# Two cross-attention layers on eight cores: the order of each engine given as a written list, with new loads, constants and weight levels

## The chip, the cores and the metric

The kernel runs on the 8 cores of one Trainium2 chip, one program on all of them, with no exchange between cores. The metric is the device time in microseconds of the slowest core. Core c computes batch c // 2 and one half (256) of its 512 rows; the other half it needs only as keys and values.

## The reference, cut to what matters

Two layers act on x (4 x 512 x 256, fp32). The first layer (its tasks are named `a`) is cross-attention to a context (4 x 64 x 192) followed by an MLP:

```python
xn = layernorm(x, ln1_w, ln1_b); yn = layernorm(y, ln2_w, ln2_b)
q = xn @ Wq; k, v = split(yn @ Wkv)                  # 16 heads of 16
x = x + (softmax(q k^T * scale) v @ Wproj + bproj)
x = x + (gelu(layernorm(x) @ W1 + b1) @ W2 + b2)
```

The second layer (`b`) quantises each of its ten weights first, and the result depends on the whole weight's extremes:

```python
delta = (max(w) - min(w)) / 255; zp = round(-min(w) / delta)
wq = clip(round(w / delta) + zp, 0, 255); w = (wq - zp) * delta
x = self_attn(layernorm(x), q1, k1, v1, o1) + x
x = cross_attn(layernorm(x), context, q2, k2, v2, o2) + x
x = (hidden * gelu_tanh(gate)) @ ff2 + b2 + x        # hidden, gate = layernorm(x) @ ff1 + b1
```

## The kernel before, in words

A core holds all its rows as two batches of 256 (b = 0, its own, and b = 1, written with a prime in the new lists), each in two tiles of 128 rows. Both batches pass the first layer; the second layer is done for b = 0, with keys and values of both. Weights, 10 MB in all, are loaded once by SyncE's DMA queue (lines 856 to 881).

The work is a graph of several hundred tasks (`graph`, line 170 on). A task is named by its step: `ln` (statistics of a norm on VectorE, 1/std on GpSimd), `lz` (normalise), `lt` (transpose on TensorE, gain and bias at the eviction), `lh` and `ll` (split into a high and a low part for one-pass matmuls), `lb` (GpSimd adds the next bias to x). Cross-attention is `q`, `max` (scores, reduced to row maxima by VectorE), `neg` (the negated maxima, transposed to rows; high and low part), `kq` and `exp` (scores again, transposed, with the maxima added by a small matmul with the matrix `sel`; ScalarE's exponential), `val`, `out1` to `out3`. `xa` is the first layer's, `xb` the second's; `sa` is self-attention, whose maxima are added into `q_stack` by `nstack`. The MLPs are `mlp0`/`down0` and `mlp1`/`down1`; `whi`, `wlo`, `hhi` and `hlo` split weights and hidden values.

Quantisation: `stats` takes a maximum and a minimum over each of 20 blocks of 512 columns (lines 1659, 1660); `ext`, `spread` and `scal` turn them into each weight's step and limits, for the eight small weights first and for ff1 and ff2 later. Then each of 20 blocks goes through three engines: ScalarE multiplies by 1/delta (`scaled`, line 1387), VectorE adds 1.5 x 2^23 and clips above (`round`, line 1676), GpSimd subtracts it again (`int`, line 957). For ff2, VectorE does it in two passes (lines 1670, 1672). q1 and k1 have no `int`; ScalarE subtracts while it writes their widened copies (`wide`, line 1379).

The order. `order` (line 497) is a list scheduler: it walks the graph with a duration for each task and takes on each engine the most urgent of the tasks that can start, where urgency is the longest path to the end, changed by hand-set amounts (`FAVOR`, `BEHIND`, `LATE`, `LATEST`). It also assigns the 8 PSUM banks and puts `warm` tasks, matmuls of the identity (line 1023), into TensorE's gaps. The result is a fixed list for each engine, which executes it strictly in that order and waits on semaphores at each task's inputs. VectorE's constants (`mask`, `sel`, `section`, `units`) are set ahead of its list (lines 1446 to 1468). `load_of` and `LOADS1` give the blocks in which the second layer's weights arrive (`w1_0`: q1, k1; `w1_1`: v1, o1; `w1_2`: k2, v2; `w1_3`: q2, o2; `w1_4`, `w1_5`: ff1; `w1_6`: ff2); the DMAs go out in the order x0, ctx, vec, kv, q, x1, proj, rows, w1_0 to w1_3, w1, w2, w1_4 to w1_6.

## Time and profile before

| | |
|---|---|
| median of 3 runs | 177.45 us (177.35 to 184.21) |
| profiled execution, span of the slowest core | 175.6 us |
| spans of the eight cores | 173.0 to 175.6 us |
| busy: TensorE, VectorE, ScalarE, GpSimd | 150.4, 128.5, 100.3, 71.1 us |
| DMA | 10.17 MB, nearly all in the first 36 us |

The span runs from the first to the last instruction of one core in one execution; the median is that of the whole device time of the runs. Of the profiled execution the page gives the span, and not a device time of its own. Busy times add up the instructions of an engine; TensorE's include the fill matmuls (27.2 us in 152 instructions, which overlap each other).

### The profile page before, as it was taken

The page shows a single profiled execution, that of the slowest core. Times are in us where ns is not written, and L with a number is a line of the kernel's source. Part 1 is how long each engine was busy: PE and PEld are TensorE (multiplying, and loading weights), DVE is VectorE, ACT ScalarE, POOL GpSimd, SP SyncE. Part 2 cuts the span into 40 slices and gives each one's busy share as a digit, 9 for nine tenths or more (in the row PEclk, how much of TensorE's full clock was granted, in tenths as well). Part 3 has the DMA queues.
Part 4 walks back from the last instruction along what each step waited for, and adds up shares of the span by engine and source line. Part 5 has one row for each costly group of instructions (what it writes and reads, how often), then busy time and mean ns, then how long its engine had stood idle before and what let it go on. Part 6 is the DMA issues. An engine that isn't in the chain of part 4 may idle for free. (4 is left out here: it accounts for less than half of the span.)

```text
span 175.6 us, 3520 instructions; the slowest of 8 cores (173.0 to 175.6 us)
## 1 busy us (share of the span) xinstructions
PE 150.4 (86%) x1278; PEld 124.4 (71%) x1278; DVE 128.5 (73%) x283; ACT 100.3 (57%) x187; POOL 71.1 (41%) x128
## 2 busy tenths in 40 slices
PE   5796299976899889999969999858949999999991
PEld 5784067654599889999868865534738867789991
DVE  6523996999999985338997898999977450475761
ACT  3233027714878978999886768978321336413950
POOL 4307309832388667898500002589505100051000
PEclk9999956999999999999987999999999999999999
DMA  4899999800000000000000000000000000000001
GB/s 91 174 322 274 326 343 347 310 26 0 7 0 0 4 0 0 0 4 0 0 6 0 0 0 4 0 4 0 0 2 4 0 0 4 0 4 0 2 0 60
DMA packets 3024, 10.17 MB, mean 58 GB/s; under 512 B 448, under 2 KB 1344, under 8 KB 2368
## 3 DMA queue, kind: packets, MB, share of 16 engines
q1 hardware_dynamic: 3008, 9.95, 18.4%
q8 instruction: 10, 0.16, 0.4%
q14 instruction: 6, 0.05, 0.1%
HBM read 9.69 MB, written 0.26 MB: 57 GB/s over the span
## 5 line engine op out<-in xcount | busy, mean ns | idle before, releaser
L1023 PE MATMUL banks<-ident 128*128 128x128 f32 x152 | 27.2, 317 | 4.3 <-DVE negmax_xa L1561 2.6
L1023 PEld LDWEIGHTS banks<-ident 128*128 128x128 f32 x152 | 22.9, 220 | 8.3 <-DVE negmax_xa L1561 3.4
L957 POOL TENSOR_TENSOR ints<-raw,magic 128x512 fp32r<-128x512 f32 x14 | 16.0, 1166 | 25.5 <-DVE raw L1676 25.5
L1555 DVE TENSOR_REDUCE negmax_of<-banks 128x4 f32<-128x1024 f32 x16 | 19.2, 1217 | 1.9 <-PE banks L1118 1.9
L910 POOL TENSOR_SCALAR vareps<-meanvar 128x2 f32<-128x2 f32 (+1 forms) x10 | 2.2, 221 | 41.1 <-DVE meanvar L1511 41.1
L1410 ACT ACTIVATE probs<-banks 128x1024 f32<-128x1024 f32 x16 | 15.4, 1027 | 4.2 <-PE banks L1159 4.2
L1659 DVE TENSOR_REDUCE ext<-raw 128x1 f32<-128x512 f32 (+1 forms) x20 | 13.4, 671 | 2.5 <-DMA raw<-in_w_dram 2.5
L1660 DVE TENSOR_REDUCE ext<-raw 128x1 f32<-128x512 f32 (+1 forms) x20 | 13.5, 674 | 0.0
L944 POOL TENSOR_TENSOR w_lo<-w,w_hi 128x512 fp32r<-128x512 f32 x8 | 10.0, 1277 | 7.6 <-ACT w_hi L1311 7.5
L935 POOL TENSOR_TENSOR xs<-xs,rows 128x256 f32<-128x256 f32 x16 | 11.6, 740 | 2.6 <-DMA rows<-in_rows_dram 1.1
L1676 DVE TENSOR_SCALAR raw<-raw,qs 128x512 f32<-128x512 f32 x16 | 12.2, 801 | 0.1
L950 POOL TENSOR_TENSOR hid_lo<-hid,hid_hi 128x256 fp32r<-128x256 f32 x16 | 11.7, 759 | 0.0
L1387 ACT ACTIVATE raw<-raw,qs 128x512 f32<-128x512 f32 x16 | 10.6, 712 | 0.3 <-POOL qs L1006 0.3
L1013 PE MATMUL banks<-hi_b,wide_k 128*128 128x256 f32 x32 | 8.7, 305 | 1.6 <-issue 1.6
L1013 PE MATMUL banks<-hi_a,w_hi 128*128 128x256 f32 x32 | 9.3, 290 | 0.7 <-issue 0.7
L1159 PE MATMUL banks<-q_stack,k_stack 64*128 64x256 f32 x64 | 7.1, 313 | 2.9 <-DVE negmax_of L1555 1.8
L1263 PE MATMUL banks<-w_hi,hid_hi 128*128 128x256 f32 x32 | 9.6, 300 | 0.0
L1159 PEld LDWEIGHTS banks<-q_stack,k_stack 64*128 64x128 f32 x64 | 4.7, 185 | 6.3 <-issue 4.8
L1337 ACT ACTIVATE full_b<-banks,vec 128x256 f32<-128x256 f32 (+1 forms) x8 | 3.9, 509 | 9.2 <-PE banks L1072 9.2
L1013 PE MATMUL banks<-hi_a,w_lo 128*128 128x256 f32 x32 | 9.1, 283 | 0.0
L1013 PE MATMUL banks<-lo_a,w_hi 128*128 128x256 f32 x32 | 9.1, 283 | 0.0
L1263 PE MATMUL banks<-w_hi,hid_lo 128*128 128x256 f32 x32 | 9.0, 283 | 0.0
(219 smaller groups left out, 434.9 us busy)
## 6 DMA issues: line engine op xcount, KB each, us to landing
raw<-in_w_dram SPq DMA_DIRECT2D x3, 1024.0 KB, 23.9
raw<-in_w_dram SPq DMA_DIRECT2D x4, 512.0 KB, 12.7
w<-in_w_dram SPq DMA_DIRECT2D x2, 1024.0 KB, 17.8
rows<-in_rows_dram SPq DMA_DIRECT2D x1, 640.0 KB, 10.3
xs<-in_x_dram SPq DMA_DIRECT2D x2, 256.0 KB, 5.3
w<-in_w_dram SPq DMA_DIRECT2D x1, 512.0 KB, 6.6
w<-in_w_dram SPq DMA_DIRECT2D x2, 256.0 KB, 7.6
out_dram<-xs SPq DMA_DIRECT2D x2, 128.0 KB, 2.1
```

What stands on the lines that cost most here:

```text
L935: nc.gpsimd.tensor_tensor(xs[:, T * b + t, :], xs[:, T * b + t, :], rows[:, r, :], ALU.add).then_inc(S(f"biased{b}"), 1)
L950: nc.gpsimd.tensor_tensor(hid0_lo[b][:, m, :], hid0[b][:, m, :], hid0_hi[b][:, m, :].bitcast(F32), ALU.subtract).then_inc(S("hid0_lo"), 1)
L957: nc.gpsimd.tensor_tensor(ints1[:, o:o + ROUND], raw1[:, o:o + ROUND], magic[:, 1:2].broadcast_to([128, ROUND]), ALU.add).then_inc(S("inte ...
L1013: last = nc.tensor.matmul(out_, lhs, rhs, start=(i == 0), stop=(i == len(pairs) - 1))
L1023: nc.tensor.matmul(o[:, 0:WARM_N], ident[:], ident[:, 0:WARM_N], start=True, stop=True)
L1159: mm = nc.tensor.matmul(o[:, par, h2 * Q:h2 * Q + Q], k_stack[r:r + ST, hp, kt * 128:kt * 128 + 128], q_stack[r:r + ST, hp, :], start=True ...
L1263: mm = nc.tensor.matmul(o[:, t * D:t * D + D], lhs, rhs, start=(m == 0 and t == 0 and i == 0), stop=(m == M - 1 and i == 2), skip_group_ch ...
L1410: nc.scalar.activation(dst, o, ACT.Exp, scale=SCALE).then_inc(release(key), 1)
L1555: nc.vector.tensor_reduce(negmax_of[:, g, t, 4 * qd:4 * qd + 4].rearrange("p (h par) -> p par h", par=2), o.rearrange("p par (h k) -> p pa ...
L1659: nc.vector.tensor_reduce(ext[0:p_, c_max:c_max + 1], raw, AX.X, ALU.max).then_inc(S(which), 1)
L1660: nc.vector.tensor_reduce(ext[0:p_, c_min:c_min + 1], raw, AX.X, ALU.min, negate=True).then_inc(S(which), 1)
L1676: nc.vector.tensor_scalar(raw1[:, o:o + ROUND], raw1[:, o:o + ROUND], MAGIC, qs[:, 4, i:i + 1], ALU.add, ALU.min).then_inc(S("rounded"), 1)
```

## The change

- `order` no longer chooses. It takes the head of a written list for each of TensorE, ScalarE, VectorE and GpSimd (`SEQUENCE`), and walks them only to place banks and fill matmuls. The durations that it walks with are partly new (`US`), and it models a lock between VectorE and GpSimd (`SHARED`, `held`). Fill matmuls are planned with `WARM_SHARE` 0.85 for 0.95 and `WARM_LEAST` 0.45 for 0.55.
- Loads: Wkv becomes `k0` and `v0`, 96 partitions each; ctx, k0 and v0 are issued on ScalarE's queue ahead of its list; SyncE issues x0, vec, q, x1, proj and then the rest in the order w1_2, rows, w1_0, w2, w1_3, w1, w1_1, w1_6, w1_4, w1_5.
- Levels: `level` (ScalarE) writes w/delta as int16, `int` (GpSimd) clips it on both sides into the weight's place, for all 20 blocks. `round` is gone. The int16 blocks lie in the space of k0, v0, q and proj, so `level` waits for the last readers of those; eight places serve twenty blocks. The first gelu of the last MLP waits for all 20 `int`.
- `neg` of the cross-attentions is one reduction on VectorE in place of four instructions; ScalarE's copy of the transposed maxima keeps the high part, and a new `nlow` on VectorE adds the low part.
- Statistics are single tasks for maximum and minimum; constants are tasks of their lists (`set:mask`, `set:sel`, `set:section`, `set:vx`, `set:neg`); `lb` of split norms waits for the last low part; `table:tanh` comes after the second cross-attention's `val`; `nstack` is ScalarE's for quad 0 alone (before: 0, 1, 2).

```diff
-BY_ACT = ["out2:xa", "lt:a1", "lt:b1", "q:xb"]
+BY_ACT = ["lt:b1", "out2:xa"]
...
-EARLY = {"xa": 3, "xb": 3}
-
-NEG_BY_ACT = (0, 1, 2)
+EARLY = {"xa": 2, "xb": 1}
+
+NEG_BY_ACT = (0,)
...
     for n, (i, a) in enumerate(ROUNDS):
-        add(ACT_, f"scaled:{n}", 0, act_us(ROUND, 1) + 0.045, [ready])
-        rounds[QN[i]] = add(DVE_, f"round:{n}", 0, 0.4, [(ACT_, f"scaled:{n}", 0)], behind=after)
+        add(ACT_, f"level:{n}", 0, act_us(ROUND, 1) + 0.045, [ready] + home_free(n),
+            behind=[(ACT_, f"level:{n - 1}", 0)] if n else [])
+        rounds[QN[i]] = add(POOL_, f"int:{n}", 0, 1.1, [(ACT_, f"level:{n}", 0)],
+                            behind=[(POOL_, f"int:{n - 1}", 0)] if n else [])
...
+    DVE_: """
+        set:sel ln:a1:0 ctxz ln:a1:1 ctxa set:mask lz:a1:0 set:section lt:a1:0 ln:a1:0' ln:a1:1' ck:xa q:xa:0 lz:a1:0'
+        max:xa:1:0 max:xa:1:1 max:xa:0:0 max:xa:0:1 lt:a1:0' neg:xa:0 stats:4:1 stats:5:0 stats:1:1 nlow:xa:0 stats:0:1
...
+    POOL_: """
...
+        int:7 lb:b1:0' int:8 int:9 int:10 set:neg int:11 ln:b2:0 ln:b2:1 lb:b2:0 int:12 int:13 int:14 int:15 int:16
+        lb:b2:1 int:17 ln:b3:0 ln:b3:1 lb:b3:0 int:18 int:19 lb:b3:1
+    """,
...
-                    pool.wait_ge(S("rounded"), int(rest[0]) + 1)
-                    nc.gpsimd.tensor_tensor(ints1[:, o:o + ROUND], raw1[:, o:o + ROUND], magic[:, 1:2].broadcast_to([128, ROUND]),
-                                            ALU.add).then_inc(S("integers"), 1)
+                    pool.wait_ge(S("leveled"), int(rest[0]) + 1)
+                    nc.gpsimd.tensor_scalar(ints1[:, o:o + ROUND], levels(int(rest[0])), qs[:, 4, i:i + 1], qs[:, 3, i:i + 1],
+                                            ALU.min, ALU.max).then_inc(S("integers"), 1)
...
         def _(act):
+            for i in range(2):
+                act.dma_start(ctx_rows[i * NK:i * NK + NK, :], ctx_in).then_inc(S("ctx_loaded"), 16)
+            for what in ("k0", "v0"):
+                o, n = OFF0[what], W0[what][0] * W0[what][1]
+                act.dma_start(w0[0:CK, o:o + n], w0_in[0:CK, o:o + n]).then_inc(S(f"{what}_loaded"), 16)
...
+                    nc.scalar.mul(levels(n), raw1[:, o:o + ROUND], qs[:, 1, i:i + 1]).then_inc(S("leveled"), 1)
...
+                    if gate_index[key] == 0:
+                        act.wait_ge(S("integers"), ints_to[QN[-1]])
...
+                elif name == "nlow":
+                    nc.vector.scalar_tensor_tensor(out=nt, in0=o[:, 0:w], scalar=lower[:, 1:2], in1=nt, op0=ALU.mult,
+                                                   op1=ALU.add).then_inc(release((f"neg:{inst}:{c}", b)), 1)
...
-                    dve.wait_ge(S("scaled"), scaled_index[f"scaled:{rest[0]}", 0] + 1)
-                    nc.vector.tensor_scalar(raw1[:, o:o + ROUND], raw1[:, o:o + ROUND], MAGIC, qs[:, 4, i:i + 1], ALU.add,
-                                            ALU.min).then_inc(S("rounded"), 1)
```

In the written lists the other steps that the prediction speaks of stand so. TensorE: `... ck:xa q:xa:0 max:xa:1:0 max:xa:1:1 max:xa:0:0 max:xa:0:1 lt:a1:0' kq:xa:0:1:0 cv:xa ...`, later `... k:sa:1 k:sa:2 k:sa:3 q:sa:1 k:sa:0 q:sa:0 q:sa:2 max:sa:0:1:0 ...`. VectorE's tasks up to the third norm's low parts (`ll:a3:0`) include 16 `stats` halves. ScalarE, at the second cross-attention's end: `... val:xb:0:1 val:xb:1:1 out2:xb:0 table:tanh out2:xb:1 ...`.

## Rows read from the trace of the kernel before

**Rows 1.** Spans and clocks of the cores, the profiled one.

```profile
core 5: 175.6 us, clock 0.971
```

**Rows 2.** Busy time by stretch: window, length, engines' busy us (instructions), clock, DMA share, GB/s.

```profile
0.00:47.91 47.91, 36.60 (x256) 27.05 (x257) 36.11 (x96) 19.13 (x38) 20.73 (x37) 0.93 0.66 203
47.91:81.88 33.97, 32.76 (x262) 31.77 (x263) 24.70 (x56) 29.16 (x57) 26.74 (x64) 1.00 0.00 1
81.88:128.97 47.09, 40.67 (x394) 30.22 (x393) 44.02 (x66) 35.01 (x50) 17.68 (x16) 0.96 0.00 1
128.97:175.60 46.63, 40.38 (x368) 35.35 (x368) 23.68 (x69) 17.05 (x44) 5.98 (x12) 1.00 0.02 7
```

**Rows 3.** Timeline, VectorE, first leg: start, us, engine, line, out<-in, [idle before <-releaser].

```profile
11.81 0.43 DVE L1509 BATCH_NORM_STATS2 six<-xs 128x6 f32<-128x256 f32 x1 [3.06 <-DMA xs<-in_x_dram]
...
14.79 0.42 DVE L1547 COPY qx_xa<-banks 128x256 f32<-128x256 f32 x1
17.71 0.69 DVE L1659 TENSOR_REDUCE ext<-raw 128x1 f32<-128x512 f32 x1 [2.50 <-DMA raw<-in_w_dram]
...
22.79 0.25 DVE L1598 CAST neghl_xa<-negmax_xa 128x16 fp32r<-128x16 f32 x2 [0.23 <-DVE negmax_xa L1561]
```

**Rows 4.** Timeline, TensorE, first batch's queries and scores.

```profile
11.61 1.89 PE L1013 MATMUL banks<-full_a,w 128*128 128x256 f32 x8
...
15.74 2.00 PE L1131 MATMUL banks<-kcb_xa,qx_xa 64*128 64x256 f32 x16
```

**Rows 5.** Busy time by stretch, two microseconds of the first leg.

```profile
24.00:26.00 2.00, 2.00 (x10) 1.49 (x12) 2.00 (x4) 0.93 (x3) 0.00 (x0) 0.50 0.99 348
```

**Rows 6.** Groups by line: count | busy us, mean ns | idle before.

```profile
L957 POOL TENSOR_TENSOR ints<-raw,magic 128x512 fp32r<-128x512 f32 x14 | 16.0, 1166 | 25.5 <-DVE raw L1676 25.5
L1659 DVE TENSOR_REDUCE ext<-raw 128x1 f32<-128x512 f32 (+1 forms) x20 | 13.4, 671 | 2.5 <-DMA raw<-in_w_dram 2.5
L1676 DVE TENSOR_SCALAR raw<-raw,qs 128x512 f32<-128x512 f32 x16 | 12.2, 801 | 0.1
L935 POOL TENSOR_TENSOR xs<-xs,rows 128x256 f32<-128x256 f32 x16 | 11.6, 740 | 2.6 <-DMA rows<-in_rows_dram 1.1 <-DVE rowz_b L1516 0.9 <-DVE rowz_a L1516 0.6
L1387 ACT ACTIVATE raw<-raw,qs 128x512 f32<-128x512 f32 x16 | 10.6, 712 | 0.3 <-POOL qs L1006 0.3
L1395 ACT CAST q_stack<-banks 2x512 fp32r<-2x512 f32 x6 | 3.4, 573 | 0.0
L1672 DVE TENSOR_SCALAR ints<-raw,qs 128x512 fp32r<-128x512 f32 x4 | 2.6, 651 | 0.1
```

**Rows 7.** Timeline, VectorE and TensorE, third leg.

```profile
111.14 3.23 DVE L1676 TENSOR_SCALAR raw<-raw,qs 128x512 f32<-128x512 f32 x4
...
118.47 0.68 DVE L1585 TENSOR_TENSOR q_stack<-banks,q_stack 128x512 fp32r<-128x512 f32 x1
...
116.64 0.66 PE L1141 MATMUL banks<-ident,neg_cols 128*128 128x128 f32 x4 [0.25 <-DVE neg_cols L1577]
...
125.54 1.04 PE L1222 MATMUL banks<-ident,o_sa 128*128 128x128 f32 x8
```

**Rows 8.** Timeline, SyncE's DMA issues.

```profile
3.95 0.43 SPq L865 DMA_DIRECT2D xs<-in_x_dram  x1
```

**Rows 9.** Chain that ended last (start, us, what), and ScalarE's first gelu of the last MLP.

```profile
148.15 1.28 ACT L1306
...
160.13 7.90 PE banks L1013 x64
168.03 3.85 PE banks L1287 x32
...
161.36 0.56 ACT L1435 ACTIVATE hid<-banks,vec,qs 128x256 f32<-128x256 f32 x1 [1.93 <-PE banks L1013]
```

**Rows 10.** Timeline, VectorE, two pairs of row normalisations.

```profile
43.19 0.73 DVE L1516 TENSOR_SCALAR rowz_a<-xs,meanvar,rstd 128x256 f32<-128x256 f32 x2
...
59.87 1.71 DVE L1516 TENSOR_SCALAR rowz_a<-xs,meanvar,rstd 128x256 f32<-128x256 f32 x2
```

453 lines of the change are left out of this document (256 added, 197 removed).

## The prediction

> **What bounds the kernel now.** I read the spans of the cores first. The profiled core needs 175.6 us between its first and last instruction [rows 1], 1.85 us less than the median of 177.45 us of the runs. I cannot tell which of the three runs was profiled, so the sum is made in the span, and 1.85 us go on top at the end. Then I cut the span at three events and asked for the busy time of each stretch [rows 2]: leg A (0 to 47.91) ends at the first up-projection matmul of the first MLP, leg B (to 81.88) at VectorE's first row maximum of self-attention, leg C (to 128.97) at its first normalisation of the self-attention output, leg D is the rest. No engine bounds all four. In B TensorE is busy 32.76 of 33.97 us; in C VectorE is busy 44.02 of 47.09; in A no engine reaches 37 of 47.91, and in D only TensorE passes half. A and D are chains of waits, B is TensorE, C is VectorE.
>
> The reader then looks at the waits in A. VectorE stands idle 3.06 us for x1, then 2.50 us for the first block of the second layer's weights, although the scores of the first batch are being written from 15.74 on [rows 3, 4]: a statistic of weights is ahead of the maxima in its queue. The negated maxima come only at 22.79. TensorE has nothing to do meanwhile, and at 24 to 26 its granted clock is 0.50, the 1.2 GHz level [rows 5]. In C the same is seen with another operation: four roundings of weights, 3.23 us, stand between two maxima at 111.14; more of them keep VectorE until 118.47 from an addition whose operand TensorE has written by 117.3, and which ScalarE's exponentials wait for; and still more keep it from the transposed output, which TensorE begins at 125.54, until leg C's end at 128.97 [rows 6, 7].
>
> **The change, leg by leg.** Durations are those of the rows; a handover between engines is taken at 0.1 us.
>
> Leg A. The new vector order has the four maxima in a row and no statistic before them. The value product now follows the query product, and the vector half of the queries precedes the second batch's normalisation; so the scores, written from 15.74 now, start about 12.8. I get there from the query product: 1.89 us [rows 4], begun near 10.0 instead of 11.61, copied by 12.4. Four maxima at 0.6 us and their packing end at about 16.5 instead of 23.3. Two things give part of it back. Splitting the maxima into high and low part takes one vector reduction instead of four instructions, but now needs a second one, `nlow`, after ScalarE's copy: no row has it; its bounds are 0 (hidden) and the 0.42 us of a 128x256 copy out of PSUM [rows 3], taken whole, plus two handovers, in each of four places. And `stats:1:1` stands before the first `nlow`; it needs a block that lands at 17.7 now, and that has some 0.4 MB more ahead of it in the new load list. I put `nlow` at 18.9 and the exponentials at 19.2; now they start near 26.5. Second, 28 half statistics lie before the first up-projection now, and 16 in the new order: 12 x 0.67 us, issued every 0.6, are 7.1 us off VectorE [rows 6]. Walked on through both batches (each engine strictly in its new order) this puts the first up-projection at 39. I add 1.5 us, half of what the clock costs now: 0.93 mean over 47.91 us is 3.4 us [rows 2]. Leg A: 40.5, with bounds 37.5 (clock held) and 47.9 (nothing gained).
>
> One wait in this walk is new. The vector queue now has the second batch's norm statistics ahead of the key copy and the first batch's queries, so x1's landing (11.81 now) is on the path. SyncE issues x1 at 3.95 [rows 3, 8]; with ctx, k0 and v0 issued by ScalarE, three issues fewer are ahead of it on SyncE and I take 10.5. The Trainium skill, "DMA: Bandwidth & Descriptors", section "Issuing engines are not separate DMA queues", says that transfers of all engines interleave on the same 16 DMA engines, so a second issuing engine saves only issue time; by it only the roughly 0.13 MB that the cut key and value loads no longer move would count, x1 would land near 11.3, and leg A would be 0.8 us longer. ScalarE's four issues lie before anything it has to do, at no cost as long as the context norm is not ready before 7.
>
> Leg B. Output transposes and projection of the second batch leave it for A (about 3.2 us of TensorE); three more of the twelve query and key products enter it, each of eight matmuls at 7.90/64 = 0.123 us [rows 9], 2.9 us. TensorE's idle 1.2 us and part of its fill matmuls can go; GpSimd, 26.74 us busy now [rows 2], is close behind and can stall the down-projection. Leg B: 32, bounds 30.5 and 36.
>
> Leg C. The roundings vanish from VectorE: 12.2 us in sixteen, 5.3 in ff2's eight (2.6 for the second of each pair, as much for the first), 17.5 in all [rows 6]. On the path they cost: 3.2 us between two maxima, about 1.2 before the addition at 118.47, and 2.85 before 128.97, since transposes begun at 125.54 could be used at 126.1 [rows 7]. Three query and key evictions already done in B take 2.0 us more. 47.09 - 3.2 - 1.2 - 2.85 - 2.0 = 37.8. ScalarE is the next in line: 35.01 us now, plus six more level writes than now in this leg at 0.62 (0.71 of one with its overlap [rows 6]), less two `nstack` of 2 x 0.573 that go to VectorE [rows 6] and three evictions, 4.3 together, is 34.4. I take 38.5, bounds 35.5 and 43.
>
> Leg D. The table load, 1.28 us [rows 9], now stands in front of the copies that the chain needs; behind them it costs 0.2: -1.1. Set 0 is normalised, projected and reduced before set 1 instead of both together, 2 us by the walk, and its output goes ahead likewise, 0.5; -2.5. Against it +0.6 for `nlow`, and the port: GpSimd has `int:12` to `int:17` beside the second cross-attention. A pair of row normalisations takes 0.73 us at 43.19 and 1.71 at 59.87, where an integer pass runs on GpSimd [rows 10]; the difference is about one such pass. I take +0.4. The skill's "SBUF — State Buffer", section "SBUF: two separate sides", says that the shared port pair goes to one of the two for the whole instruction and the other is blocked; by it the one normalisation exposed there would wait out a full pass, 1.17 us [rows 6], and leg D would be 0.8 longer. Then there is a wait that the new graph does not have but the code has: the first gelu waits for all twenty integer passes. GpSimd's last are `lb:b3:0`, which waits for the last low part, then `int:18`, `int:19`: 0.74 + 2 x 1.17 after 160.0 is 163.1, against the first gelu's 161.36 now [rows 9]. ScalarE's eight gelus and casts then take 7.2 us at 0.9 each instead of 8.3 with pauses, and the down-projection, 3.85 us behind the 7.90 [rows 9], waits at most 0.5. Leg D: 44, bounds 42.5 and 48.
>
> The integer pass itself (int16 in, two pointer operands) is in no row. Bounds: 0.6 us, as quick as a 128x512 statistic, and 3.5, three times the nearest row, the old pass of 1.17, which I take.
>
> Sum: 40.5 + 32 + 38.5 + 44 = 155.0, plus 2.4 for some fifty handovers taken 0.05 too short, 157.4 of span, plus 1.85: 159.2, say 159.
>
> **Rivals.**
> 1. *Leg A does not move.* Deferred statistics, loads in a new order and ScalarE's weight casts ahead of the second batch's exponentials hold the first up-projection at 46 or later; B stays at 34. For it: DMA is busy for two thirds of leg A [rows 2]. Against it: the 2.50 us stall is in a queue order that is gone. C and D alone give 8.6 + 2.6 = 11.2: 177.45 - 11.2 = 166, up to 173 with half of C.
> 2. *The integer pass is slow.* At 3.5 us `int:8` to `int:10` end 7 us later and hold `set:neg`, thus the first `neg:sa`; in the tail the gate on `int:19` adds 2 x 2.3 and the delayed third norm some 3. 159 + 15 = 174, no change. Below 2 us it costs under 1.
> 3. *Slower: the clock falls in B.* The fill matmuls are planned thinner (a least share of 0.45 instead of 0.55). Rows show 0.50 after a stretch with almost no matmuls [rows 5]. In B and C TensorE has 73 us of work; at half clock each microsecond costs one more. From 18 us at that level the gain is gone, from 22 the kernel is slower by 2%; a whole leg B so gives 159 + 31 = 190. Against it: TensorE is fed more densely than before, and B has 1.00 now.
> 4. *The change does not do what it says:* an order written out is only as good as the durations it was found with. If waits eat the gain in each leg, 174 to 181.
>
> **How the numbers follow.** Forecast (152 to 165) 0.60; rival 1 (165 to 173.9) 0.20; rivals 2 and 4 (within 2% of 177.45, 173.9 to 181.0) 0.12; rival 3, 0.05; better than 152, if C reaches ScalarE's bound and the clock holds, 0.03. Two per cent is about what a measurement of this kernel tells from no change. Faster 0.83, same 0.12, slower 0.05. All four lower bounds at once give 146 + 1.85 = 148; three of them met by two thirds give 151, the low end. The range reaches up to 170, beyond which a third of rival 1 lies: some 0.75 to 0.8 of the chances.
>
> **What would show it.** First up-projection near 40 instead of 47.91, no statistic before the first four maxima, exponentials from 19 to 20 (leg A right). First self-attention maximum near 73; first normalisation of its output near 111, with VectorE idle in between and ScalarE the busiest (leg C right). GpSimd's integer pass at or under 1.2 us. First gelu of the last MLP held by GpSimd by 1 to 2 us. Wrong: a granted clock under 0.9 in B; x1 landing after 11; a DMA as releaser of a vector instruction for more than 2 us; ScalarE waiting for GpSimd's integers before 150.

## The result, and the profile after

The changed kernel takes 157.68 us (median, 155.57 to 170.15), the kernel before beside it 177.4; the ratio is 0.879 with an interval of 0.872 to 0.886, so it is 12% faster. The same code run again among the experiments gave 156.23 us and 0.8775 [0.8713, 0.8837]; the experiments are read against that. The predicted 159 and the range of 151 to 170 hold. Two of the four runs, 158.97 and 170.15 us, had cores with a lower granted clock, and every ratio in this document is taken over the runs without such cores. The profiled run took 155.57 us, 153.8 of them between the first and the last instruction.

The page of the changed kernel: busy time by engine, then the busy share and the granted clock in 40 slices of the span, and the chain that ended last.

```profile
span 153.8 us, 3589 instructions; the slowest of 8 cores (152.6 to 153.8 us)
...
PE 146.1 (95%) x1300; PEld 123.1 (80%) x1300; DVE 115.2 (75%) x259; ACT 97.7 (64%) x185; POOL 69.7 (45%) x132
...
PE   5989999999999999999999989999999999999990
...
DVE  5658979999999998969999998971056752772772
ACT  2131159981786859999998999999811266434840
POOL 7302425495498989966777800000003960127000
PEclk9999999999999999999999999999999999999999
...
PE 69%; POOL 11%; DVE 8%; DMA 6%; issue 2%; ACTq 1%; ACT 1%; DVEq 0%; POOLq 0%
```

The reader is to see the clock row: full speed in every slice, where rows 2 had means of 0.93 in leg A and 0.96 in leg C. TensorE's 95% contains 27.5 us of fill matmuls (the group on identity, below), so it is not a bound by itself. The four legs, cut at the same events as in rows 2, in the same columns:

```profile
0.00:40.40 40.40, 37.92 (x304) 30.64 (x304) 32.86 (x87) 18.73 (x37) 18.01 (x33) 1.00 0.78 238
40.40:73.63 33.23, 32.85 (x266) 31.72 (x266) 30.82 (x66) 27.34 (x56) 28.53 (x67) 1.00 0.01 2
73.63:112.09 38.46, 37.89 (x378) 27.34 (x378) 27.95 (x42) 34.86 (x50) 11.32 (x15) 1.00 0.01 2
112.09:153.80 41.71, 37.48 (x358) 33.37 (x356) 23.54 (x66) 16.78 (x44) 11.88 (x20) 1.00 0.02 8
```

| leg | before | predicted | after |
|---|---|---|---|
| A | 47.91 | 40.5 | 40.53 |
| B | 33.97 | 32 | 33.10 |
| C | 47.09 | 38.5 | 38.46 |
| D | 46.63 | 44 | 41.71 |

(The windows cut A at 40.40, its event is at 40.53.) B and C come out equal to within 0.1 us on all eight cores, here and in the repeat, D within 0.35 us. A varies by 1.5 us from core to core (39.2 to 40.7 us in these two runs, means 39.9 and 40.0), and in three later runs whose edits leave leg A alone it is 39.4 to 43.1 us, with means of 40.4 to 40.6. So an edit that touches only B, C or D can be read from its leg on eight cores far more finely than from the time of the program, and the experiments are read so. An edit of leg A needs the mean of the eight cores, and even that moves by some 0.7 us without an edit.

Groups by line of the changed kernel:

```profile
L1070 PE MATMUL banks<-ident 128*128 128x128 f32 x174 | 27.5, 302 | 1.6 <-POOL ident L941 1.6
...
L1630 DVE TENSOR_REDUCE negmax_of<-banks 128x4 f32<-128x1024 f32 x16 | 19.2, 1221 | 0.5 <-PE banks L1165 0.2
...
L1476 ACT ACTIVATE probs<-banks 128x1024 f32<-128x1024 f32 x16 | 15.6, 1026 | 0.4 <-PE banks L1206 0.2
...
L1004 POOL TENSOR_SCALAR ints<-lev_kv,qs 128x512 fp32r<-128x512 int16 x12 | 9.2, 771 | 0.8 <-ACT lev_kv L1453 0.8
```

VectorE's maxima and ScalarE's exponentials of self-attention stand idle 0.5 and 0.4 us in all. The integer pass takes 0.77 us, against 1.17 for the old one [rows 6]: my taken value was the old pass.

The first batch of leg A and the handing over of C to D, from the timeline:

```profile
9.72 0.80 ACT L1369 ACTIVATE ctx_t_xa<-banks,vec 96x128 f32<-96x128 f32 x2 [5.20 <-PE banks L1080]
...
10.92 1.08 PE L1060 MATMUL banks<-ctx_t_xa,w 96*128 96x64 f32 x8 [0.65 <-DMA w<-in_w_dram]
...
12.00 0.43 DVE L1584 BATCH_NORM_STATS2 six<-xs 128x6 f32<-128x256 f32 x1 [1.06 <-DMA xs<-in_x_dram]
...
15.13 2.48 DVE L1636 TENSOR_REDUCE negmax_xa<-banks 128x8 f32<-128x512 f32 x4
17.98 0.21 DVE L1671 TENSOR_REDUCE neghl_xa<-negmax_xa 128x64 f32<-128x64 f32 x1
...
20.28 0.69 DVE L1741 TENSOR_REDUCE ext<-raw 128x1 f32<-128x512 f32 x1 [0.91 <-DMA raw<-in_w_dram]
20.88 0.47 DVE L1679 SCALAR_TENSOR_TENSOR neg_t_xa<-banks,lower,neg_t_xa 128x256 fp32r<-128x256 f32 x1
...
21.84 1.08 ACT L1476 ACTIVATE xprobs_xa<-banks 128x512 f32<-128x512 f32 x2
...
112.09 0.26 DVE L1685 RECIPROCAL rsum_sa<-banks 128x16 f32<-128x16 f32 x1 [7.22 <-PE banks L1269]
```

The four maxima run in a row, 2.48 us, with no statistic before them, and their packing is done at 18.2 (16.5 was predicted; before, the first of its four instructions began at 22.79 [rows 3]). x1 lands at 12.00 on this core, which I had listed as a sign of a wrong step (10.5 was taken, "after 11" was wrong). Over the eight cores it lands at 9.8 to 12.4 us, 11.1 in the mean, and VectorE waits for it on four of them; in the kernel before it was 10.2 to 12.9, 12.0 in the mean. The exponentials begin at 21.84, not between 19 and 20. The last row is the sign for leg C: VectorE now waits 7.22 us for the transposed output, which hangs on ScalarE's exponentials.

### The profile page after: what moved, and what is told of

It reads as the page before. It is cut to its first block, busy times and chain, and to the rows that moved or that the text cites. A ratio compares the mean times of both kernels' runs of the same rounds, so it can differ in the third digit from the quotient of the medians.

```text
span 153.8 us, 3589 instructions; the slowest of 8 cores (152.6 to 153.8 us)
## 1 busy us (share of the span) xinstructions
PE 146.1 (95%) x1300; PEld 123.1 (80%) x1300; DVE 115.2 (75%) x259; ACT 97.7 (64%) x185; POOL 69.7 (45%) x132
## 4 chain that ended last, share of the span: by engine, by line
PE 69%; POOL 11%; DVE 8%; DMA 6%; issue 2%; ACTq 1%; ACT 1%; DVEq 0%; POOLq 0%
PE banks L1060 22%; PE banks L1070 7%; DMA w<-in_w_dram 6%; PE banks L1244 5%; POOL hid_lo L997 5%; PE banks L1231 5%; PE banks L1165 4%; PE banks L1206 4%; PE banks L1178 4%; PE banks L1310 3%; PE banks L1334 3%; PE banks L1119 3%; PE banks L1259 2%; PE banks L1269 2%; PE banks L1278 2%
## 5 line engine op out<-in xcount | busy, mean ns | idle before, releaser
L1070 PE MATMUL banks<-ident 128*128 128x128 f32 x174 | 27.5, 302 | 1.6 <-POOL ident L941 1.6
L1070 PEld LDWEIGHTS banks<-ident 128*128 128x128 f32 x174 | 24.3, 211 | 3.6 <-POOL ident L941 1.6
L1630 DVE TENSOR_REDUCE negmax_of<-banks 128x4 f32<-128x1024 f32 x16 | 19.2, 1221 | 0.5 <-PE banks L1165 0.2
L1741 DVE TENSOR_REDUCE ext<-raw 128x1 f32<-128x512 f32 (+1 forms) x20 | 13.2, 671 | 0.9 <-DMA raw<-in_w_dram 0.9
L1739 DVE TENSOR_REDUCE ext<-raw 128x1 f32<-128x512 f32 (+1 forms) x20 | 12.9, 670 | 0.0
L1453 ACT ACTIVATE lev_kv<-raw,qs 128x512 int16<-128x512 f32 x12 | 8.4, 717 | 2.1 <-POOL qs L1053 2.0
L1004 POOL TENSOR_SCALAR ints<-lev_kv,qs 128x512 fp32r<-128x512 int16 x12 | 9.2, 771 | 0.8 <-ACT lev_kv L1453 0.8
L1310 PE MATMUL banks<-w_lo,hid_hi 128*128 128x256 f32 x32 | 9.0, 283 | 0.0
L1492 ACT ACTIVATE hid<-banks,vec 128x256 f32<-128x256 f32 x16 | 7.2, 472 | 2.8 <-PE banks L1060 2.8
L1244 PE MATMUL banks<-probs,vx 128*32 128x256 f32 x128 | 9.0, 387 | 0.0
L1060 PE MATMUL banks<-hi_b,wide_k 128*128 128x256 f32 x32 | 8.1, 292 | 0.0
## 6 DMA issues: line engine op xcount, KB each, us to landing
rows<-in_rows_dram SPq DMA_DIRECT2D x1, 640.0 KB, 13.7
```

The costliest lines, as they stand in the source:

```text
L1004: nc.gpsimd.tensor_scalar(ints1[:, o:o + ROUND], levels(int(rest[0])), qs[:, 4, i:i + 1], qs[:, 3, i:i + 1], ALU.min, ALU.max).then_inc(S( ...
L1060: last = nc.tensor.matmul(out_, lhs, rhs, start=(i == 0), stop=(i == len(pairs) - 1))
L1070: nc.tensor.matmul(o[:, 0:WARM_N], ident[:], ident[:, 0:WARM_N], start=True, stop=True)
L1244: mm = nc.tensor.matmul(bank(pv)[VW * j:VW * j + VW, 0:Q], vx[:, kt, h * VS:h * VS + VW], probs[:, (KT * qd + kt) % NP, j % 2 * 2 + j // 2 ...
L1310: mm = nc.tensor.matmul(o[:, t * D:t * D + D], lhs, rhs, start=(m == 0 and t == 0 and i == 0), stop=(m == M - 1 and i == 2), skip_group_ch ...
L1630: nc.vector.tensor_reduce(negmax_of[:, g, t, 4 * qd:4 * qd + 4].rearrange("p (h par) -> p par h", par=2), o.rearrange("p par (h k) -> p pa ...
```

## The experiments

Before the first four, my theory was that both halves of the change work in their own right: operations moved off VectorE, and head-of-line waits removed. The rivals were that the operations alone, or the order alone, make the gain.

**The new operations with the old scheduler.** Tasks, loads and durations of the changed kernel; the list scheduler of before with its hand-set amounts in place of the written lists:

```diff
-SEQUENCE = {PE: """ctx:xa ctx:xb ...""", ...}
+WINDOW = 0.15; ...            # amounts of before, those of `round` given to `level`
 def order(tasks):
-    heads = {e: [... SEQUENCE[e].split()] ...}
+    ...                        # the priorities of before
```

> The changed kernel with all its new operations, loads and durations, but ordered by the list scheduler of the kernel before (urgency and its hand-set amounts) instead of the written lists. If the gain comes from the operations, it keeps most of it: 157 to 163 us. If it comes from the order, it loses most of it: 166 to 172. My sum put 7.2 (roundings) and 1.1 (table load) of some 20 us on operations and the rest on order, so I expect 164 to 170.

Measured: 177.22 us, ratio 0.995 [0.9913, 0.9986]. All three expectations miss: of the 22 us between the kernel before (178.3 beside these runs) and the change (156.2), 21 need the order. The hand-set amounts are those of the old operations and were not searched again for the new ones, so the run shows what the operations give under that scheduler, and not the most that any scheduler could get from them. The trace (the slowest core, 175.3 us) shows that the operations did leave VectorE, and where the time went instead. Two stretches of busy time, and the first normalisation of the self-attention output:

```profile
80.07:129.70 49.63, 45.41 (x416) 33.35 (x416) 31.21 (x53) 30.57 (x43) 9.76 (x27) 0.93 0.01 2
...
119.00:128.00 9.00, 8.65 (x80) 4.92 (x80) 0.00 (x0) 6.61 (x10) 1.18 (x2) 0.62 0.01 2
...
129.70 0.26 DVE L1672 RECIPROCAL rsum_sa<-banks 128x16 f32<-128x16 f32 x1 [13.95 <-PE banks L1256]
```

In leg C (49.63 us) VectorE is busy only 31.21, where it had 44.02 of 47.09 [rows 2], and then idles 13.95 us. TensorE's 45.41 contain 44 fill matmuls and stretches at the lower clock. The second batch's first key product is in TensorE's order so late that it is copied at 95.15, the maxima last until 113.5, and seven of the value products' eight-matmul groups (56 matmuls, 4.31 us) run only after 123.8, when the exponentials are over, at a mean clock of 0.62 for the nine microseconds before 128.

**Maxima first, in the kernel before.** One reordering and nothing else:

```diff
 ORDER, WHERE = order(TASKS)
+end = ORDER.index((DVE_, "neg:xa:0", 0))
+late = [k for k in ORDER[:end] if k[0] == DVE_ and k[1].startswith("stats")]
+ORDER = [k for k in ORDER[:end] if k not in late] + [ORDER[end]] + late + ORDER[end + 1:]
```

> The kernel before with one thing moved: the weight statistics that stand ahead of the first batch's negated maxima in VectorE's list follow them. If leg A was long because of that queue order (my theory), the negated maxima come near 18.5 instead of 22.8, the clock does not fall to 1.2 GHz after 22, and the first up-projection comes 2 to 4 us earlier; the end moves by about as much, 173.5 to 175.5 us. The full 7.4 us needs the deferral of twelve more statistics too. If the loads or the order as a whole made leg A short (rival), this moves the end by less than 1 us: 176.5 to 177.5.

Measured: 178.8 us, ratio 1.0027 [0.9981, 1.0074]. My theory fell. On core 2 the packing begins at 21.38, and the next wait in a queue took the place of the first:

```profile
21.38 0.25 DVE L1607 CAST neghl_xa<-negmax_xa 128x16 fp32r<-128x16 f32 x2 [0.23 <-DVE negmax_xa L1570]
...
25.53 1.66 ACT L1320 CAST w_hi<-w 128x512 fp32r<-128x512 f32 x3 [2.52 <-DMA w<-in_w_dram]
...
27.10 2.05 ACT L1419 ACTIVATE xprobs_xa<-banks 128x512 f32<-128x512 f32 x4
27.74 2.50 PE L1022 MATMUL banks<-full_a,w 128*128 128x256 f32 x5 [3.40 <-ACT xprobs_xa L1419]
```

ScalarE has three casts of the MLP's weights ahead of the exponentials, and they wait 2.52 us for their load; TensorE waits 3.40 us for ScalarE and its queries then cost 0.5 us a matmul. This core is not the clearest, since its maxima also waited 2.04 us for scores that took 3.39 us instead of 2.00. On core 5 the packing begins at 19.25, 3.5 us before the 22.79 of rows 3, and the exponentials still at 28.32, because there the casts wait 4.84 us for their load. The 2.50 us stall of rows 3 was real and worth nothing alone.

**No roundings, in the kernel before.** VectorE's 16 roundings and the first pass over ff2's four pairs cut to one column; the weights are then not rounded, which is the part of the computation that is left out.

```diff
-    nc.vector.tensor_scalar(v, v, qs[:, 1, i:i + 1], MAGIC, ALU.mult, ALU.add)
+    nc.vector.tensor_scalar(v[:, 0:1], v[:, 0:1], qs[:, 1, i:i + 1], 0.0, ALU.mult, ALU.add)
...
-    nc.vector.tensor_scalar(raw1[:, o:o + ROUND], raw1[:, o:o + ROUND], MAGIC, ...
+    nc.vector.tensor_scalar(raw1[:, o:o + 1], raw1[:, o:o + 1], 0.0, ...
```

> The kernel before with VectorE's roundings cut to one column of 512 (all sixteen, and the first of each of ff2's four pairs); the weights are then not rounded, so a part of the computation is left out. It takes 14.9 of the 17.5 us of rounding off VectorE and nothing else, and no order changes. My theory prices roundings on the path of leg C at 3.2 + 1.2 + 2.85 = 7.2 us, of which about 6 are reached here: 171 to 172.5 us. If another engine stands right behind VectorE in leg C (rival: ScalarE or TensorE at the list of before), under 3 us: 174.5 or more.

Measured: 172.67 us, ratio 0.9681 [0.9622, 0.974], 5.6 us less; leg C is 41.2 us on six cores and 42.7 on two. That is close to the expectation: about 6 us less was expected, and the time is 0.2 us above its upper end. Some 14.8 us of work (12.2 + 2.6) off the busiest engine of the leg give 5.6: the rest of VectorE's queue waits for TensorE and ScalarE in the old order. Leg C itself gives 4.4 us of them and leg B 0.6, if cores of one kind are compared, because in the kernel before leg C is 45.55 us on five cores and 47.08 on three:

```profile
82.94:128.50 45.56, 39.13 (x394) 28.88 (x393) 43.84 (x65) 35.01 (x50) 17.68 (x16) 1.00 0.01 1
```

This is core 0 of the kernel before. Core 5, of rows 2, does the same work in 47.09, with a granted clock of 0.77 from 92 to 97 us, and cores 3 and 4 have 0.81 there.

**The changed kernel again**, unaltered, as the measure for the rest.

> The changed kernel once more, beside the others of this group, so that they can be compared with it on one chip. Expected: 155.5 to 158 us, first up-projection near 40.5, first self-attention maximum near 73.6, first normalisation of its output near 112.

Measured: 156.23 us, ratio 0.8775 [0.8713, 0.8837].

**The roundings' load given back, in the new order.**

```diff
     nc.vector.tensor_reduce(negmax_of[:, g, t, ...], o..., AX.X, ALU.max, negate=True)
+    nc.vector.tensor_scalar(o_rows["xb", 0][:], rows[:, 0:T, :], MAGIC, lower[:, 0:1], ALU.add, ALU.subtract)
```

> The changed kernel, order and all, with a load like that of the 16 old roundings given back to VectorE: a 128x512 pass between two SBUF tensors behind each of the 16 self-attention maxima (0.6 to 0.8 us each, 10 to 13 in all; its output is used by nobody). In the old order, taking the roundings away gave 5.6 us. Theory: VectorE's maxima gate the packing, hence ScalarE's exponentials, so 8 of the 16 stand ahead of the first packing and all ahead of the last; leg C grows by 5 to 9 us from 38.46 and the time comes to 161 to 165: moving the work off VectorE and the order are each worth it only with the other. Rival: VectorE idles 10.5 of the 38.46 us of leg C, 7.2 of them at its end, and ScalarE (34.9 busy) bounds it: under +3 us, 156 to 159, and the order alone is the gain.

Measured: 162.19 us, ratio 0.9064 [0.8983, 0.9145], against 0.8775. Leg C is 42.95 us on seven cores instead of 38.46 and B and D are unchanged (33.1, and 41.2 to 41.7). The sixteen passes took 9.0 us, so half of what was added lands on the path, 4.5 us, just under the theory's interval and well over the rival's. The time grew by 6.0 us and lies in the theory's range; what is over the 4.5 comes from single cores: core 5 had 45.51 in leg C at a mean clock of 0.92, and core 6 a leg A of 43.10, where k0 and x1 landed late.

```profile
L1636 DVE TENSOR_SCALAR o_rows_xb<-rows,lower 128x512 f32<-128x512 f32 x16 | 9.0, 565 | 0.0
...
115.95 0.26 DVE L1693 RECIPROCAL rsum_sa<-banks 128x16 f32<-128x16 f32 x1 [7.21 <-PE banks L1269]
```

The idle 7.2 us before the normalisation is the same as without the load. It is no reserve: it is the time from the last packed maxima through four exponentials, value products and transposes, and it moves with them. An idle stretch at the end of an engine's part covers nothing that stands ahead of it.

**The integer pass at 3.3 us.** Rival 2, made: each pass four times with a wait between.

```diff
+    for _n in range(3):
+        step(nc.gpsimd.tensor_scalar(ints1[:, o:o + ROUND], levels(n), qs[:, 4, i:i + 1], qs[:, 3, i:i + 1], ALU.min, ALU.max))
     nc.gpsimd.tensor_scalar(ints1[:, o:o + ROUND], levels(n), qs[:, 4, i:i + 1], qs[:, 3, i:i + 1], ALU.min, ALU.max)
```

> The changed kernel with each of GpSimd's 20 integer passes done four times in a row with a wait between them, 4 x 0.77 = 3.1 us and some handover, about 3.3 us each instead of 0.77: the duration that the prediction's second rival gave the pass. The prediction priced this at 174 (leg B later by the passes of the k and q chunks, C by that of v, D by ff1 and ff2). My theory now: passes 0 to 10 run while GpSimd has 0.8 us between them, so 8 of them lengthen the chain to the self-attention by about 8 x 2 = 16 us less GpSimd's idle of some 6 us in leg B: +10, and 12 to 17 stand inside leg D behind norm b2 with 6 x 2.5 = 15 us, of which about half is covered: +7; time 170 to 178. Rival: GpSimd is busy only 45 per cent of the span, so it absorbs them: under 163.

Measured: 200.76 us, ratio 1.1257 [1.1144, 1.137]: 44.5 us more, where the prediction gave 15 and my expectation 14 to 22. The 60 extra passes take 46.4 us, and GpSimd is busy 59% of the span. On core 5 leg B is 38.2 us (+5), C 62.3 (+24), D 53.8 (+12). The third leg of core 0, and three rows in it, TensorE, then VectorE twice:

```profile
79.19:142.76 63.57, 48.58 (x378) 34.74 (x378) 28.91 (x42) 35.36 (x50) 34.24 (x49) 0.76 0.01 1
...
92.22 2.05 PE L1063 MATMUL banks<-ints,ctx_t_xb 96*128 96x256 f32 x4 [7.88 <-POOL ints L1013]
...
96.63 1.22 DVE L1633 TENSOR_REDUCE negmax_of<-banks 128x4 f32<-128x1024 f32 x1 [9.32 <-PE banks L1168]
...
113.43 0.63 DVE L1653 TENSOR_TENSOR negmax_sa<-negmax_of 128x8 f32<-128x8 f32 x1 [6.93 <-POOL neg_cols L979]
```

TensorE's written order has the second cross-attention's values, which need v2's integers, in the middle of the self-attention's scores. A late integer thus stops the maxima, 9.32 us, through a product that has nothing to do with them; then `set:neg` (eleven passes are ahead of it) holds the first packing, 6.93 us. I had counted the dependence on `set:neg` and not the products queued on TensorE behind the late one. The waits are not the whole of it. After them TensorE ran at the lower clock: 0.50 from 89 to 99 us and again from 114 to 129, with TensorE busy for all of 119 to 129, and 0.76 as the mean of the leg. So the 44.5 us are exposed passes and slower matmuls together, and how they divide is not shown.

**No fill matmuls after the first group.**

```diff
-            if n and open_:
+            if n and open_ and start < 12.0:
```

> The changed kernel without the 128 fill matmuls that stand in TensorE's gaps after the first one (27 groups of fills in the changed kernel, 1 here; the real work is whole). My theory: the new order keeps TensorE dense by itself, the longest stretches between real matmuls being 1.7 us (at 35.2, 115.5, 133.4, 136.6 of the span) and 0.4 to 0.8 elsewhere; the clock stays at full in legs A to C, and only in leg D (53 per cent of the stretch 112 to 138 is real work) may it fall for some us. Time 155 to 160, most likely 157.5, against 156.2 with fills. Rival: the fills carry the clock as they did in the kernel before (0.50 granted in a stretch of leg A there); without them it falls in several stretches and each matmul there takes twice as long: 163 to 172, the granted clock below 0.9 in leg D.

Measured: 162.29 us, ratio 0.9021 [0.8873, 0.9169], so some 4 us slower than with fills (the interval is wide). On a core whose leg C kept its clock, the four legs:

```profile
0.00:40.60 40.60, 35.51 (x285) 27.30 (x286) 32.34 (x89) 19.53 (x38) 19.36 (x34) 1.00 0.77 237
40.60:73.90 33.30, 32.71 (x268) 31.78 (x266) 30.59 (x65) 27.35 (x55) 28.46 (x66) 1.00 0.01 1
73.90:112.40 38.50, 34.55 (x348) 23.61 (x347) 28.47 (x47) 34.18 (x51) 10.58 (x13) 1.00 0.01 2
112.40:155.00 42.60, 31.84 (x278) 26.46 (x276) 22.22 (x61) 16.79 (x43) 11.87 (x20) 0.88 0.02 8
```

Both are partly right. The real work alone holds the clock in B, nearly holds it in A (means of 0.96 to 1.00 up to 40 us), and holds it in C on six cores of eight, where that leg is even 1.1 us shorter (37.3 by its events); in D the clock falls on every core (0.88 here) and D takes 43.3 to 46.3 us instead of 41.7. Two cores lost up to 2.3 us in C. The order does not do without fills.

**Three loads back on SyncE's queue.**

```diff
-BY_ACT_QUEUE = ("ctx", "k0", "v0")
+BY_ACT_QUEUE = ()
```

> The changed kernel with ctx, k0 and v0 issued by SyncE again, in the same order of loads. On ScalarE's queue k0 was issued at about 2.4 and landed at 10.9, v0 after it, x1 (SyncE) landed at 12.0. If a queue of its own is what brings them early, then k0 lands later here and x1 with it, leg A longer by 1 to 2 us: 157 to 158.5. Rival: the queues share the same transfer engines, and what is issued first lands first: same landings within 0.5 us and the time within 0.5 us of 156.2.

Measured: 156.73 us, ratio 0.8786 [0.871, 0.8863]: the same time. The landings go against the theory. Moments of landing in us, mean of eight cores and range, w1_2 and w1_0 being the first two blocks of the second layer's weights:

| load | changed kernel | again | all on SyncE |
|---|---|---|---|
| k0 | 9.6 (8.5 to 10.8) | 9.8 (8.7 to 10.9) | 7.4 (6.7 to 8.2) |
| x1 | 11.1 (9.8 to 12.4) | 11.2 (9.9 to 12.1) | 11.2 (9.8 to 13.4) |
| w1_2 | 13.3 (12.0 to 15.1) | 13.7 (12.4 to 14.8) | 15.5 (14.4 to 16.4) |
| w1_0 | 18.6 (17.1 to 20.3) | 19.0 (18.2 to 20.1) | 20.4 (19.3 to 21.6) |

x1 is issued at 4.44 instead of 2.17 and lands when it did. Single cores mislead here: core 4 has x1 late,

```profile
13.45 0.43 DVE L1583 BATCH_NORM_STATS2 six<-xs 128x6 f32<-128x256 f32 x1 [2.21 <-DMA xs<-in_x_dram]
```

but core 3 of the same run has it at 9.8, and the run of the row sets below, which leaves the loads alone, has a core at 13.45 too. k0 lands 2.2 us earlier and not later. What the second issuing queue does bring forward is the end of the list, since SyncE comes to w1_2 2.2 us sooner: it lands about 2 us earlier, w1_0 1.4 to 1.8. Leg A is 41.0 us in the mean of the cores, against 39.9 and 40.0 in the two runs and up to 40.6 where nothing in it was edited. The theory is refuted for k0 and x1, and the rival holds for x1 and for the time.

**Four waits of leg A removed at once.**

```diff
-ctxz ... lt:a1:0 ln:a1:0' ln:a1:1' ck:xa q:xa:0 lz:a1:0'
+ctxz ... lt:a1:0 ck:xa q:xa:0 ln:a1:0' ln:a1:1' lz:a1:0'
-... stats:1:1 nlow:xa:0
+... nlow:xa:0 stats:1:1
+            if start < 10.0: n = min(n, 16)      # fills
+            # ScalarE issues k0 ahead of ctx
```

> The changed kernel with four head-of-line waits of leg A taken out: k0 issued ahead of ctx on ScalarE's queue; the first group of fill matmuls 32 instead of 46, so that the context's transposes need not wait from 7.1 to 9.2; VectorE's masking of the first keys and q copy ahead of the second group's statistics, which wait for x1 until 12.0; the low half of the negated maxima (20.88) ahead of a weight statistic that waits 0.9 us for its load. My theory: leg A is a chain of such waits, the exponentials come at 19.5 to 20.5 instead of 21.84, first mlp0 matmul 39 to 39.8 instead of 40.5, time 154.5 to 155.7 against 156.2 (nothing after leg A changes). Rival: the second group's chain, which hangs on x1, or ScalarE's w_hi and GpSimd's w_lo behind w1 set the end of leg A (w_lo ends at 35.7), and the time stays within 0.3 us.

Measured: 165.05 us, ratio 0.9239 [0.9144, 0.9335], 8.8 us slower, and both expectations fail. All of it is in leg A, 46 to 50 us; B, C and D are as before to 0.3 us.

```profile
7.92 0.36 DVE L1561 BATCH_NORM_STATS2 ctx_six<-ctx_rows 128x6 f32<-128x192 f32 x1 [2.55 <-DMA ctx_rows<-in_ctx_dram]
...
18.59 1.53 DVE L1596 TENSOR_SCALAR rowz_a<-xs,meanvar,rstd 128x256 f32<-128x256 f32 x2 [1.16 <-POOL rstd L958]
20.04 2.47 DVE L1641 TENSOR_REDUCE negmax_xa<-banks 128x8 f32<-128x512 f32 x4
```

and the busy time of the core in three stretches (TensorE's clock is the third number from the end):

```profile
7.50:10.30 2.80, 0.64 (x5) 0.44 (x4) 1.61 (x6) 0.00 (x0) 1.38 (x4) 0.93 0.98 297
10.30:13.00 2.70, 2.70 (x15) 2.68 (x14) 1.59 (x11) 0.80 (x2) 0.26 (x1) 0.50 0.95 209
```

Each edit that took something out of one queue's way put it into another's. Behind k0, ctx landed at 7.9 instead of 5.2, and it stands ahead of the first batch's norm in VectorE's and GpSimd's lists. TensorE, its fills now done at 7.7, had 0.64 us of work in 2.80, and the clock was 0.50 in the next stretch. The statistics of the second batch, now behind the query copy, made the second batch's normalised rows later (18.59), and these still stand ahead of the first batch's maxima, which had been computed by 18.5 and were reduced only from 20.04.

**Three small edits that leave those chains alone.**

```diff
-... stats:1:1 nlow:xa:0                                 # VectorE
+... nlow:xa:0 stats:1:1
-... ln:b3:0 ln:b3:1 lb:b3:0 int:18 int:19 lb:b3:1       # GpSimd
+... int:18 int:19 ln:b3:0 ln:b3:1 lb:b3:0 lb:b3:1
+            if 72.0 < start < 108.0: n = 0              # no fills in leg C
```

> The changed kernel with three edits: the low half of the negated maxima stands ahead of the weight statistic that waits for its load (it could run at 20.2 and runs at 20.88); GpSimd's last two integer passes stand ahead of the third norm's scalars, so that the last MLP's first gelu, held 1.1 us by them at 140.69, is free; and the nine groups of fill matmuls inside leg C are left out (without fills leg C was 37.3 us on two cores at full clock, with them 38.46). Nothing of the second group's or the context's chain is touched. My theory: -0.5, 0 and -1.1: 154.0 to 155.2, against 156.2, ratio to the kernel before 0.866 to 0.873. Rival: leg A ends by the second group's chain and the clock falls in leg C: 156 to 158.

Measured: 159.61 us, ratio 0.8839 [0.8769, 0.8909], no better and perhaps a little worse than the change. By legs each edit can be read. Moving `nlow` gained nothing. Core 2, where the packing begins at 17.34:

```profile
18.84 1.89 PE L1062 MATMUL banks<-full_a,w 128*128 128x256 f32 x8
...
19.62 0.48 DVE L1681 SCALAR_TENSOR_TENSOR neg_t_xa<-banks,lower,neg_t_xa 128x256 fp32r<-128x256 f32 x1 [0.89 <-ACT neg_t_xa L1428]
...
20.66 0.51 PE L1221 MATMUL banks<-neg_t_xa,sel 64*128 64x256 f32 x4
```

The exponentials begin at 21.09, 3.75 us behind the packing. In the unaltered change that distance is 3.74 to 3.77 us on seven cores and 3.86 on the profiled one, the only one where the statistic held `nlow` for long. What holds them is TensorE: the second batch's queries, 1.89 us, stand ahead of the product with `sel`. And the statistic moved behind `nlow` now precedes the second batch's query copy, which stays in the way: leg A is 40.7 us in the mean (39.9 to 41.8), 0.8 more than in the change. The first up-projection stands in TensorE's list behind the second batch's output projection (38.49 to 40.45 on core 5 of the change). Freeing the first gelu left D at 41.4 to 41.7: that wait costs 0.1 us at most, and the prediction had at most 0.5. Without fills leg C was 37.6 on four cores and 39.0 to 40.4 on the other four, where the clock fell; core 0:

```profile
90.00:100.00 10.00, 8.84 (x68) 4.76 (x66) 7.34 (x13) 8.13 (x11) 0.00 (x0) 0.66 0.00 1
```

Against the 38.46 with fills, they cost 0.9 us on a core that does not need them and save 0.6 to 1.9 on one that does, and the slowest core is what counts.

**The row sets of the second cross-attention together.** In the lists of VectorE, TensorE and ScalarE, both sets up to the packing before either exponential:

```diff
-... lz:b2:0 ln:b2:1 lt:b2:0 lz:b2:1 q:xb:0 lt:b2:1 max:xb:0:0 max:xb:1:0 neg:xb:0 q:xb:1 nlow:xb:0 max:xb:1:1 ...
+... ln:b2:1 lz:b2:0 lz:b2:1 lt:b2:0 lt:b2:1 q:xb:0 q:xb:1 max:xb:0:0 max:xb:1:0 max:xb:1:1 max:xb:0:1 neg:xb:0 ...
```

> The changed kernel, with the second cross-attention's two row sets taken together again up to the exponentials (both transposed, projected and reduced before the first is packed) instead of one after the other; the output part is left as it is. Leg D of the change was 4.9 us shorter than before, and the prediction gave 2 us of a smaller sum to this. My theory: it is the largest single part, +1.5 to +3 in leg D: 158 to 159.5. Rival: TensorE and VectorE do the same work in either order and the gain lies in table, output and MLP: under +0.7, 156 to 157.

Measured: ratio 0.893 [0.8862, 0.8998] (159.22 us). Leg D is 43.1 to 43.5 us on all eight cores instead of 41.5 to 41.8: +1.6 in the mean, inside the theory; B and C are as they were, and A (39.5 to 41.4) was not edited.

**The table load ahead of the value copies.**

```diff
-exp:xb:1:0:1 exp:xb:1:1:1 val:xb:0:1 val:xb:1:1 out2:xb:0 table:tanh out2:xb:1
+exp:xb:1:0:1 exp:xb:1:1:1 table:tanh val:xb:0:1 val:xb:1:1 out2:xb:0 out2:xb:1
```

> The changed kernel with ScalarE's table load of the last gelu (1.28 us) ahead of the two value copies of the second row set again, as in the kernel before. The prediction priced this at 1.1 us of leg D. My theory: the copies wait for it, but part is covered since the value products themselves end after the last exponential: +0.6 to +1.2, 156.8 to 157.5. Rival: it is hidden wherever it stands, since ScalarE idles over half of leg D: within 0.3 us of 156.2.

Measured: ratio 0.8834 [0.8763, 0.8905] (158.48 us), too coarse to decide; leg D, 42.2 to 42.6 us on all eight cores, does: +0.75, the theory's size. ScalarE on core 4, then on core 5 of the changed kernel:

```profile
127.94 1.21 ACT L1476 ACTIVATE xprobs_xb<-banks 128x256 f32<-128x256 f32 x4 [0.38 <-PE banks L1219]
129.17 1.28 ACT L1358 ACT_TABLE_LOAD   x1
...
130.57 0.63 ACT L1483 COPY oc_xb<-banks 128x256 f32<-128x256 f32 x2
```

```profile
127.84 1.21 ACT L1476 ACTIVATE xprobs_xb<-banks 128x256 f32<-128x256 f32 x4 [0.38 <-PE banks L1219]
129.54 0.65 ACT L1483 COPY oc_xb<-banks 128x256 f32<-128x256 f32 x2 [0.49 <-PE banks L1259]
```

The copies begin 1.03 us later, after exponentials that began 0.10 later; the value products' own 0.49 us cover part of the load's 1.28.

## Why the prediction was right, and where it was not

The time and three of the four legs came out as worked; not every step did.

*Leg A, 40.5 against 40.53.* The size is right, the way only in part. Confirmed: no statistic before the maxima, which run in 2.48 us. Missed: the packing (18.2, not 16.5), the exponentials (21.84, not 19.2), and x1 (12.00 here and 11.1 in the mean, not 10.5). The step that failed is the start of the first queries, taken at 10.0 and read at 11.83. On core 1 neither x1 nor k0 was waited for, and the queries still began at 11.30 and the scores at 13.85 instead of 12.8. Ahead of the queries stands the context's key product (10.39 there), ahead of that ScalarE's copy of the transposed context, and the transposes, whose operand was ready at 7.6, ran only at 9.0, behind a group of fill matmuls. On the profiled core k0, landing at 10.8, added its share; over the eight cores it was waited for on two. I had followed x1 through the new queues, and neither k0 nor the fills. Against the 2.6 us that the exponentials are late stand 1.5 us of clock that I had kept and that was not spent (it was 1.00 throughout); where the rest was made up was not read. The profiled core is also the longest of its run in this leg, whose mean is 39.9. That the first leg agrees to 0.03 us is luck.

*x1's landing.* The mean of 11.1 us lies on the side of the rule that I had set beside my own figure: the Trainium skill, "DMA: Bandwidth & Descriptors", section "Issuing engines are not separate DMA queues", by which a second issuing engine saves only issue time, 11.3 by the estimate made with it. The trace agrees with it more closely than with my 10.5: with all issues on SyncE x1 was issued 2.3 us later and landed at 11.2 in the mean.

*Leg B, 32 against 33.10.* TensorE is busy 32.85 of 33.23, so this is the one leg that is a bound of an engine. What I had going in was right: 58 matmuls of queries and keys begin in it against 34 before, the three products. Two other terms were too large a gain. From the starts of its matmuls, the output part that left took 2.7 us and not 3.2, and the 192 matmuls of the MLP came 0.64 us slower (24.5 for 23.9), which my sum did not have.

*Leg C, 38.5 against 38.46.* The mechanism holds. ScalarE is busy 34.86 us (34.4 predicted), VectorE 27.95, and it waits 7.22 at the end. The size is right in part by luck, through a term that I had at nothing. The 47.09 us that I subtracted from contain 1.5 us of clock, since with the same work leg C took 45.55 on five cores of the kernel before, the profiled core not among them. After the change every core has 38.46 at 1.00. So the removed work and waits gave 7.1 us and the clock 1.5, and I had given all 8.6 to work and waits. The removal of the roundings is worth 5.6 us in the old order, and giving back 9.0 us of such load costs 4.5 of leg C in the new one. With the new operations under the old scheduler C was 49.63.

*Leg D, 44 against 41.71.* This is the term that was mis-sized: -4.9 instead of -2.6. The parts that experiments isolate were close, the row sets -1.6 (I took 2) and the table -0.75 (I took 1.1). The port's +0.4 did not exist: GpSimd's passes begin at 120.27, after the second pair of row normalisations that I had in mind, since `lb:b2:0` ahead of them in its list waits for that pair. For `nlow`, +0.6, nothing was measured by itself. That leaves about 2.6 us. By the traces, the last exponentials end 16.96 us into D instead of 19.16 (-2.2), the last row normalisation before the MLP begins at 23.79 instead of 28.04 (2.05 more), and the MLP at 26.26 instead of 31.16 (0.65 more). Before, all four value copies stood behind the table load and the last exponential, and no output work could begin ahead of them; now the first set's output runs beside the second set's exponentials. To this I had given 0.5, and by the traces it is between 1 and 2. That is read from the traces and was not tested by an edit of its own, so the cause of the 2.6 us stays open.

*The tail.* The first gelu was held by GpSimd at 140.69 as predicted (from 139.6 at the earliest), and moving the two passes away changed D by 0.1 us at most.

*The rivals.* Leg A moved (rival 1). The clock did not fall anywhere (rival 3), but that is the fills' doing: without them D ran at 0.88. The integer pass was quick (rival 2), but its price had been wrong by a factor of three: at 3.3 us it is 200 us, and not "no change"; a chance given to it would have belonged under slower. Rival 4 did not happen. Its premise, that an order is only as good as the durations it was found with, is supported by the runs that alter a duration or a landing: the written lists lost 8.8 us for four small edits of leg A, and 44.5 us for passes four times as long, a part of which is the clock.

*What I had not seen.* I argued the gain leg by leg as removed work and removed waits. No single removal gives it: the maxima first give nothing that the interval resolves, the roundings 5.6, all new operations together under the old scheduler about 1, and the new order with the load given back 9.4% of the 12.2% (ratios 0.9064 and 0.8775). Order and operations are each worth most with the other; the shares do not add up, and how much the order would give with all of the old operations is open, since the load given back was 9.0 us and not the old 17.5.

## What to carry to other kernels

When every engine runs a fixed list, a wait at the head of one queue is worth removing only together with the next one behind it: read the same moment in all engines' lists before pricing it, and follow each load to whoever stands behind its first user. Idle time at the end of an engine's stretch is no cover for work ahead of it. Where legs of a program are exact to 0.1 us from core to core, read an edit from its leg in the profile, since the program's time may not resolve it. Where they are not, as in the stretch with the loads, compare all eight cores: two rows from two different cores, 12.00 and 13.45 for the same load, show a difference that the means, 11.1 and 11.2, do not have. And before subtracting from a leg, ask whether the profiled core paid for the clock in it.

## What the runs showed of the hardware

- The cores of one run fell apart in the clock at the same work: without fills in leg C, four cores kept 1.00 and needed 37.6 us, four had stretches down to 0.50 to 0.66 and needed 39.0 to 40.4.
- A 128x512 pass of VectorE between two SBUF tensors took 0.47 to 0.48 us each of the ten times that GpSimd was idle, and 0.48, 0.56, 0.61, 0.82, 0.88 and 0.95 us when it ran beside GpSimd instructions. The longest of them, on core 0 of the run with the roundings' load, and the GpSimd memory set that it ran beside:

```profile
87.31 1.80 POOL L973 MEMSET neg_cols<- 128x2048 f32 x1
...
88.44 0.95 DVE L1636 TENSOR_SCALAR o_rows_xb<-rows,lower 128x512 f32<-128x512 f32 x1
```

It took 0.48 us more than a pass beside an idle GpSimd, when the memory set had 0.67 us still to run, and ended 0.28 us after it: about the size of the port term that I had looked for in leg D. The other four long ones also ended 0.27 to 0.28 us after the GpSimd instruction that was running when they began, whether that had 0.27 or 0.61 us still to run. The Trainium skill, "SBUF — State Buffer", section "SBUF: two separate sides", says that VectorE is blocked for the whole of a GpSimd instruction that holds the shared port pair; these five passes agree with it, and no experiment isolated it.
- GpSimd's pass from int16 to fp32r with two pointer operands over 128x512 takes 0.77 us, a third less than its tensor-tensor pass in fp32 of the same size, 1.17 [rows 6].
